# Graph preparation rebuilt on wide bf16 one-hot squares, with the first eight tiles of the first layer fetched beside it

## The chip, the cores and the metric

One core of one Trainium2 chip runs the whole program in one launch. The metric is the device time of one execution in microseconds (us).

## What is computed

Four graph layers follow each other on 10,000 nodes with 512 features; each is added to its input and layer-normalised. The graph has 10,000 edges, sorted by destination. This case is about what is computed from the indices before the first layer, and about that layer's first tiles:

```python
# first layer
msg = jax.nn.relu(x[src] + edge_attr)
agg = jax.ops.segment_sum(msg, dst, num_segments=x.shape[0])
h = jax.nn.relu((x + agg) @ W1 + b1) @ W2 + b2        # then a batch norm of x + h
# second layer: degrees of the sources;  fourth: degrees of the destinations
deg = jax.ops.segment_sum(jnp.ones(row.shape[0], dtype=x.dtype), row, num_segments=n)
# third: segments start at src, counts from dst - src + 1
starts = graph[:, 0]; counts = (graph[:, 1] - graph[:, 0] + 1).astype(input.dtype)
seg_ids = jnp.searchsorted(starts, jnp.arange(n), side='right') - 1
means = segment_sum(input, seg_ids) / counts[:, None]
```

## The kernel before, in words

Nodes are cut into 80 tiles of 128. A block named the preparation (lines 183 to 505) makes all tables from the indices; an all-engine barrier ends it (`end_phase`), and the first layer's block begins (from line 742).

**Preparation.** SyncE loads eight small arrays. VectorE splits source and destination numbers into a high part (tile, 0 to 79) and a low part (place in the tile, 0 to 127), and finds the leaf of a search path for each node (lines 278 to 288). Then comes a loop over the 80 columns of 128 edges, four slots deep: VectorE, ScalarE and GpSimd each write one-hot squares of one column (VectorE lines 304 to 307, ScalarE 232 and 236 as Relu(1 - (x - i)^2), GpSimd 212) and TensorE multiplies "low" by "high" squares, summing the degree of every node in `psS` and `psD` and two leaf tables in f32 in `psL` (464 to 466). Only after the loop are degrees summed to tile counts (474), these to starts of each tile's run of edges (476), and the run is gathered by GpSimd (219). From the run VectorE makes index fields for the message gathers (337 to 379), TensorE turns them (481, 483), VectorE writes `IDX`, `dlA`, `dlB` (385 to 392). Last come the segments: scans over the leaf tables, carries, keys (394 to 449), with TensorE turning small rows between.

**First layer.** A software pipeline in program order on each engine, rounds of four tiles (`pipe`, line 515): GpSimd gathers six pieces for two tiles (`gather`: `gA`, `mA` twice, `gB`, `mB`; line 774) after copying their indices to `slotidx` (789); VectorE adds them (`addA`, `addB`), ScalarE takes the Relu into the high half, VectorE the low half (`lowA`, `lowB`); TensorE sums them by one-hot squares (`sums`, 994 to 997). A round later VectorE adds x (`with_x`), TensorE turns the result (1006), the halves are made (`low_h`), and a further round later come the products with W1 (`first`, 1017) and W2 (`second`, 1027). Before its first round the block loads and splits the weights (746, 937, 831), clears the gather buffers on GpSimd and VectorE (767, 768, 813, 814) and makes `real` and `dlR`.

## Time and profile before

| | |
|---|---|
| median of 3 runs | 1737.16 us (1736.91 to 1742.72) |
| profiled execution | 1736.31 us, its span 1734.5 us |
| granted TensorE clock, mean | 0.942 |
| busy, TensorE / VectorE / ScalarE / GpSimd | 88% / 82% / 55% / 53% |

The profile is one execution. Its slices are fortieths of the span, 43 us each. Instructions are named by engine (PE = TensorE, DVE = VectorE, ACT = ScalarE, POOL = GpSimd, SP = SyncE; PEld = weight load), line and tile.

### The profile page before, as it was taken

Reading aid. Unit: us, or ns where it says so; the run is one execution under the profiler, and the core shown is the slowest. Engines: PE = TensorE matmul, PEld = TensorE weight load, DVE = VectorE, ACT = ScalarE, POOL = GpSimd, SP = SyncE. Lnnn points to the kernel's source line nnn. Section 1 sums busy time; section 2 is a strip of 40 time slices with the busy share of each in tenths; the row PEclk is TensorE's granted clock in tenths of the full one; section 3 lists DMA queues with packets and bytes.
Section 4 is the critical chain, followed back from the end, with each engine's and each line's share of the span. In section 5 each row is a group of like instructions: output and inputs, shape, how many; then the busy total and the mean of one; then the engine's idle time right before and its main releaser. Section 6 shows DMA issues by size and latency. Waiting matters only on the chain. (4 is left out here: it accounts for less than half of the span.)

```text
span 1734.5 us, 33025 instructions
## 1 busy us (share of the span) xinstructions
PE 1521.7 (88%) x6713; PEld 1072.8 (62%) x6713; DVE 1427.7 (82%) x3128; ACT 948.3 (55%) x1894; POOL 923.7 (53%) x1076
## 2 busy tenths in 40 slices
PE   4731699999999999948999997899997999969996
PEld 1310588888888888736887785334333777756553
DVE  7875688888888888549999995799996888848887
ACT  5931345455454545415666665688883333337776
POOL 4625775444455550015655552766532777767773
PEclk9965799999999999968999999999998999989998
DMA  1004474545545452235776673666641111114665
GB/s 45 0 4 150 118 207 139 166 140 150 148 144 164 142 153 60 61 115 182 229 225 214 220 233 123 205 193 190 193 146 39 50 49 49 50 54 147 190 192 173
DMA packets 152322, 236.42 MB, mean 136 GB/s; under 512 B 30371, under 2 KB 61715, under 8 KB 152272
## 3 DMA queue, kind: packets, MB, share of 16 engines
q1 hardware_dynamic: 119568, 169.01, 30.9%
q0 software_dynamic: 32704, 66.86, 13.5%
q8 instruction: 16, 0.26, 0.1%
q14 instruction: 34, 0.28, 0.1%
HBM read 203.18 MB, written 68.20 MB: 156 GB/s over the span
## 5 line engine op out<-in xcount | busy, mean ns | idle before, releaser
L1027 PE MATMUL psU<-w2p,gT 128*128 128x512 f32 x960 | 239.6, 402 | 2.2 <-DVE gT L876 2.2
L1017 PE MATMUL psG<-hT,w1p 128*128 128x512 f32 x960 | 235.1, 398 | 5.4 <-DVE hT L871 5.4
L1306 PE MATMUL n_psU<-wt_parts,n_xT 128*128 128x512 f32 x960 | 235.2, 394 | 0.0
L1017 PEld LDWEIGHTS psG<-hT,w1p 128*128 128x128 f32 x960 | 181.9, 190 | 49.2 <-issue 5.8
L1306 PEld LDWEIGHTS n_psU<-wt_parts,n_xT 128*128 128x128 f32 x960 | 181.8, 189 | 38.1
L1027 PEld LDWEIGHTS psU<-w2p,gT 128*128 128x128 f32 x960 | 177.1, 189 | 41.3 <-DVE gT L876 2.7
L774 POOL DMA_INDIRECT gA<-in_x,slotidx x80 | 92.4, 1155 | 173.7 <-issue 162.8
L1182 POOL TENSOR_TENSOR X<-X,aB 128x512 f32 (+1 forms) x80 | 110.7, 1387 | 138.2 <-DMA X<-d_dram 137.3
L972 ACT ACTIVATE sq<-ds,real 128x512 f32<-128x512 f32 x80 | 58.0, 725 | 125.3 <-DVE ds L884 125.3
L1382 POOL DMA_INDIRECT n_gA<-table,n_idx x80 | 87.0, 1087 | 57.8 <-issue 57.0
L1657 ACT ACTIVATE n_xT<-n_psT 128x512 f32<-128x512 f32 x80 | 47.8, 597 | 115.7 <-PE n_psT L1682 115.7
L1532 PE MATMUL n_psA<-n_gA,n_ohA 128*128 128x512 f32 x160 | 86.8, 625 | 18.9 <-DMA n_gB<-table,n_idx 16.4
L1611 POOL TENSOR_TENSOR X<-n_xn,cl 128x512 f32 (+1 forms) x80 | 102.3, 1279 | 0.4 <-DVE n_xn L1104 0.4
L774 POOL DMA_INDIRECT mA<-in_ea,slotidx x80 | 82.1, 1026 | 24.4 <-issue 24.1
L944 ACT ACTIVATE pA<-mA 128x512 fp32r<-128x512 f32 x80 | 50.3, 629 | 77.7 <-DVE mA L838 77.7
L1773 POOL DMA_INDIRECT n_gA<-table,n_idx x80 | 80.3, 1004 | 22.5 <-issue 17.7
L1219 DVE TENSOR_TENSOR n_x<-n_x,cB 128x512 f32<-128x512 f32 x80 | 84.9, 1061 | 7.8 <-DMA n_x<-in_x 7.8
L1904 PE MATMUL n_psO<-wls,n_aT 128*128 128x512 f32 x160 | 90.5, 650 | 0.0
L1280 ACT ACTIVATE n_h<-n_psU,dis 128x512 f32<-128x512 f32 x80 | 54.9, 686 | 63.3 <-PE n_psU L1306 58.5
L866 DVE TENSOR_TENSOR hs<-psA,xs 128x512 f32<-128x512 f32 x80 | 55.0, 689 | 38.4 <-PE psA L997 18.8
L1264 ACT ACTIVATE n_xn<-X,n_nb,n_rs 128x512 f32 (+1 forms) x80 | 65.1, 814 | 38.6 <-DVE n_nb L1243 38.5
L1540 PE MATMUL n_psF<-X,cB 128*128 (+1 forms) x160 | 82.9, 607 | 3.0 <-ACT X L1504 3.0
(332 smaller groups left out, 3994.9 us busy)
## 6 DMA issues: line engine op xcount, KB each, us to landing
xs<-in_x SPq DMA_DIRECT2D x80, 256.0 KB, 3.8
d_dram<-ds SPq DMA_DIRECT2D x80, 256.0 KB, 3.1
X<-d_dram SPq DMA_DIRECT2D x80, 256.0 KB, 3.6
n_x<-in_x SPq DMA_DIRECT2D x80, 256.0 KB, 3.0
table<-n_h SPq DMA_DIRECT2D x80, 256.0 KB, 3.1
n_y<-table SPq DMA_DIRECT2D x80, 256.0 KB
out_x<-n_xo SPq DMA_DIRECT2D x80, 256.0 KB
n_rid<-rid_dram SPq DMA_DIRECT2D x80, 64.0 KB, 2.9
```

The costliest lines, as they stand in the source:

```text
L774: pool.indirect_dma_start(out=into, out_offset=None, in_=table, in_offset=bass.IndirectOffsetOnAxis(ap=slotidx[:, v, field:field + 1], axi ...
L1017: last_one = mm(psG[m % 2][:, :], w1p[:, i, c, f], hT[:, j, c, :], start=c + i + j == 0, stop=c + i == DC)
L1027: last_one = mm(psU[u % 2][:, :], gT[:, i, c, f], w2p[:, j, c, :], start=c + i + j == 0, stop=c + i == DC)
L1182: nc.gpsimd.tensor_tensor(state(t), state(t), aB[:], ALU.mult).then_inc(da_in, 1)
L1219: V.tensor_tensor(xl[:, u % 2, :], xl[:, u % 2, :], cB[:], ALU.add).then_inc(xc_in, 1)
L1306: last_one = mm(psU[u % 2][:, :], xT[:, u % 2, i, f], wp[:, j, c, :], start=False, stop=c + i == DC)
L1382: pool.indirect_dma_start(out=into, out_offset=None, in_=table, in_offset=bass.IndirectOffsetOnAxis(ap=slotidx[:, c, k, field:field + 1], ...
L1532: mm(psA[u % 4][:, :], ohA[:, u % Q, :], gA[:, u, :], start=True, stop=False)
L1540: mm(psF[:, :], kh[:, u % 2, :], state(t), start=first_one, stop=last_one).then_inc(F_done, 1)
L1611: nc.gpsimd.tensor_tensor(state(t), xn[:, u % 2, :], cl[:], ALU.add).then_inc(X_in, 1)
L1773: pool.indirect_dma_start(out=into, out_offset=None, in_=table, in_offset=bass.IndirectOffsetOnAxis(ap=slotidx[:, c, k, field:field + 1], ...
L1904: mm(psO[u % 4][:, :], aT[:, u % Q, :], ws[:], start=True, stop=True).then_inc(O_done, 1)
```

## The change

- The one-hot squares are made 16 columns (a chunk, `CH`) at a time by one VectorE instruction in bf16, from a wide iota `iota_w` [128, 128, 16] that ScalarE writes, against a row of 16 numbers repeated over all values; the 16 lie innermost. Five chunks replace 80 steps. TensorE reads one column of a chunk with a step of 16 elements.
- The destinations' high squares (`dst_hi`, five chunks, kept) come first, and the tile counts are summed from them alone, so the run's gather and the index fields come ahead of most histogram work. The index casts of the A rows no longer wait for the B rows' transposes.
- Leaf tables in bf16: four weighted copies of the leaf's high square (`leaf_w`: partition plus 1 on ScalarE, column number, high and low part of the count on VectorE) give 4 matmuls of 128 columns for each column of edges, in place of an f32 one of 256.
- Weights, biases and the first eight x tiles are loaded in the preparation, the weights split there; gather buffers are cleared by GpSimd at its start; the first eight tiles' 24 gathers are issued from `IDX` as soon as it is there. The first layer skips them (`q < 2`).
- Reciprocals of the degrees move to the end of VectorE's preparation; VectorE has one short loop of six steps less for the fields.

```diff
-                    for i, (to, of) in enumerate(((sc, src_cols), (dc, dst_cols), (steps, dst_steps), (pth, path),
+                    for i, (to, of) in enumerate(((dc, dst_cols), (sc, src_cols), (steps, dst_steps), (pth, path),
...
+                    sp.dma_start(ds[:], w1.rearrange("(c p) n -> p c n", p=P)).then_inc(w_ld[0], 16)
+                    sp.dma_start(hs[:], w2.rearrange("(c p) n -> p c n", p=P)).then_inc(w_ld[1], 16)
+                    sp.dma_start(b1s[:], b1).then_inc(w_ld[2], 16)
+                    sp.dma_start(bn_in[:], bn_cols).then_inc(w_ld[3], 16)
+                    for t in range(2 * Q):
+                        sp.dma_start(xs[:, t, :], x[rows(t), :]).then_inc(xs_ld[t], 16)
...
-                    pool.wait_ge(ev["parts_in"], 1)
-                    with pool.Fori(0, NT // (2 * SLOTS)) as k:
-                        for h in (0, 1):
-                            c = k * 2 * SLOTS + h * SLOTS
-                            nc.gpsimd.tensor_copy(src_col[:, h, :], part[:, 1, bass.ds(c, SLOTS)]
-                                                  ).then_inc(p_src_col, 1)
-                            pool.wait_ge(p_src_col, k * 2 + h + 1)
-                            for u in range(SLOTS):
-                                pool.wait_ge(p_hot_used, c + u + 1)
-                                pool.nop().then_inc(p_src_seen, 1)
-                                nc.gpsimd.tensor_scalar(hot[:, u, 0, :], iota_h[:], src_col[:, h, u:u + 1], None,
-                                                        ALU.is_equal).then_inc(p_hot_src, 1)
...
+                    nc.gpsimd.iota(column_i[:], [[P, NT]], base=0, channel_multiplier=0).then_inc(p_iota, 1)
+                    for to in (gA, mA, gB, mB):
+                        pool.memset(to[:], 0.0).then_inc(clear, 1)
...
+                    def fetch(into, table, k, field, signal):
+                        pool.indirect_dma_start(
+                            out=into, out_offset=None, in_=table,
+                            in_offset=bass.IndirectOffsetOnAxis(ap=IDX[:, k, field:field + 1], axis=0),
+                            bounds_check=N - 1, oob_is_err=False).then_inc(signal, 16)
+                    pool.wait_ge(clear, 4)
+                    pool.wait_ge(ev["index_A"], 1)
+                    for k in range(Q):
+                        for u in (0, 1):
+                            fetch(gA[:, 2 * k + u, :], x, k, SRC_A + u, gA_ld[2 * k + u])
+                        for u in (0, 1):
+                            fetch(mA[:, 2 * k + u, :], ea, k, EID_A + u, mA_ld[2 * k + u])
+                        if k == 0:
+                            pool.wait_ge(ev["index_B"], 1)
+                        fetch(gB[:, k, :], x, k, SRC_B, gB_ld[k])
+                        fetch(mB[:, k, :], ea, k, EID_B, mB_ld[k])
...
+                    act.wait_ge(p_iota, 1)
+                    nc.scalar.activation(iota_w[:], iota_i[:].rearrange("p (v o) -> p v o", o=1).to_broadcast([P, P, CH]),
+                                         ACT.Copy).then_inc(wide_in, 1)
+
+                    act.wait_ge(src_col_in, 1)
+                    for k in range(NCH):
+                        if k >= 2:
+                            act.wait_ge(lo_used, NCH + k - 1)
+                        for j in range(CH):
+                            c = k * CH + j
+                            nc.scalar.activation(src_hi[:, k % 2, :, j], iota[:, 0:NT], ACT.Square, scale=-1.0,
+                                                 bias=src_hi_col[:, c:c + 1]).then_inc(far_in, 1)
+                        act.wait_ge(far_in, CH * (k + 1))
+                        nc.scalar.activation(src_hi[:, k % 2, :, :], src_hi[:, k % 2, :, :], ACT.Relu, scale=-1.0,
+                                             bias=ones[:, 0:1]).then_inc(src_hi_in, 1)
+                        if k in (2, 3):
+                            of, to, i = ((ds, w1p, 0), (hs, w2p, 1))[k - 2]
+                            act.wait_ge(w_ld[i], 16)
+                            nc.scalar.activation(to[:, 0, :, :], of[:], ACT.Copy).then_inc(w_hi, 1)
+
+                    for k in range(NCH):
+                        act.wait_ge(leaf_hi_in, k + 1)
+                        if k >= 1:
+                            act.wait_ge(lo_used, 2 * NCH + k)
+                        nc.scalar.activation(leaf_w[:, 0, :, :], leaf_hi[:, k % 2, :, :], ACT.Copy,
+                                             scale=pcol1[:, 0:1]).then_inc(leaf_0_in, 1)
...
-                    with dve.Fori(0, NT // SLOTS) as k:
...
-                            V.tensor_scalar(hot[:, u, 1, :], iota_h[:], col(3), None, ALU.is_equal)
-                            V.tensor_scalar(hot_leaf[:, u, 0, 0:NT], iota[:, 0:NT], col(4), None, ALU.is_equal)
-                            for f, by in enumerate((leaf, count)):
-                                last_one = V.tensor_scalar(hot_leaf[:, u, 1 + f, :], iota[:], col(5),
-                                                           by[:, bass.ds(c, 1)], ALU.is_equal, ALU.mult)
-                            last_one.then_inc(p_hot, 1)
...
+                    dve.wait_ge(ld[0], 16)
+                    parts(dc, 2)
+                    dve.wait_ge(wide_in, 1)
+                    for k in range(NCH):
+                        V.tensor_tensor(dst_hi[:, k, :, :], iota_w[:, 0:NT, :], over_values(part_h[:, 2, chunk(k)], NT),
+                                        ALU.is_equal).then_inc(dst_hi_in, 1)
+                    dve.wait_ge(ld[1], 16)
+                    parts(sc, 0)
+                    V.tensor_copy(src_hi_col[:], part_i[:, 0, :]).then_inc(src_col_in, 1)
...
-                    dve.wait_ge(p_sqrt, 2)
-                    step(V.reciprocal(dis1[:], deg[:, 0, :]))
-                    step(V.reciprocal(dis3[:], deg[:, 1, :]))
...
+                    def low_hots(i, field, k):
+                        if i >= 2:
+                            dve.wait_ge(lo_used, i - 1)
+                        V.tensor_tensor(lo[:, i % 2, :, :], iota_w[:], over_values(part_h[:, field, chunk(k)], P),
+                                        ALU.is_equal).then_inc(lo_in, 1)
+                    low_hots(0, 3, 0)
+                    low_hots(1, 3, 1)
+                    for i in (3, 4):
+                        dve.wait_ge(ld[i], 16)
+                    step(V.tensor_tensor(pr[:], pth[:], pr[:], ALU.mult))
 
...
+                    half = slice(0, HALF)
...
+                    step(V.tensor_copy(fld[:, 3:6, HALF:P], fld[:, 3:6, half]))
...
+                    dve.nop().then_inc(ev["index_A"], 1)
+                    dve.wait_ge(ev["fields_turned"], 2)
...
+                    for k in range(2, NCH):
+                        low_hots(k, 3, k)
+                    for k in range(NCH):
+                        low_hots(NCH + k, 1, k)
+                    for k in range(NCH):
+                        if k >= 2:
+                            dve.wait_ge(leaf_1_in, 3 * (k - 1))
+                            dve.wait_ge(leaf_0_in, k - 1)
+                        if k == 0:
+                            dve.wait_ge(lo_used, 2)
+                        V.tensor_tensor(leaf_hi[:, k % 2, :, :], iota_w[:, 0:NT, :],
+                                        over_values(part_h[:, 4, chunk(k)], NT), ALU.is_equal).then_inc(leaf_hi_in, 1)
+                        low_hots(2 * NCH + k, 5, k)
+                        dve.wait_ge(leaf_hi_in, k + 1)
+                        if k >= 1:
+                            dve.wait_ge(lo_used, 2 * NCH + k)
+                        for f in range(3):
+                            V.tensor_tensor(leaf_w[:, 1 + f, :, :], leaf_hi[:, k % 2, :, :],
+                                            over_values(weight[:, f, chunk(k)], NT), ALU.mult).then_inc(leaf_1_in, 1)
+                    for i, (w, of) in enumerate(((w1p, ds), (w2p, hs))):
+                        dve.wait_ge(w_hi, i + 1)
+                        V.tensor_tensor(w[:, 1, :, :], of[:], w[:, 0, :, :], ALU.subtract)
+
+                    dve.wait_ge(ev["degrees_summed"], 1)
+                    V.tensor_scalar(deg[:, 0, :], psS[:, 0:NT], 1.0, None, ALU.add)
...
+                    dve.wait_ge(p_sqrt, 2)
+                    V.reciprocal(dis1[:], deg[:, 0, :])
+                    V.reciprocal(dis3[:], deg[:, 1, :])
...
+                    for k in range(NCH):
+                        pe.wait_ge(dst_hi_in, k + 1)
+                        for j in range(CH):
+                            mm(psX[0:NT, 0:1], dst_hi[:, k, :, j], ones_h[:, 0:1], start=False, stop=False)
+                    hold_open(psX, NT, 1, False).then_inc(ev["tile_counts"], 1)
...
+                    def targets(k):
+                        pe.wait_ge(lo_in, k + 1)
+                        for j in range(CH):
+                            last_one = mm(psD[:, 0:NT], lo[:, k % 2, :, j], dst_hi[:, k, :, j], start=False, stop=False)
+                        last_one.then_inc(lo_used, 1)
+                    targets(0)
+                    targets(1)
...
+                    for k in range(NCH):
+                        i = NCH + k
+                        pe.wait_ge(lo_in, i + 1)
+                        pe.wait_ge(src_hi_in, k + 1)
+                        for j in range(CH):
+                            last_one = mm(psS[:, 0:NT], lo[:, i % 2, :, j], src_hi[:, k % 2, :, j],
+                                          start=False, stop=False)
+                        last_one.then_inc(lo_used, 1)
...
+                    for k in range(NCH):
+                        i = 2 * NCH + k
+                        pe.wait_ge(lo_in, i + 1)
+                        pe.wait_ge(leaf_0_in, k + 1)
+                        pe.wait_ge(leaf_1_in, 3 * (k + 1))
+                        for j in range(CH):
+                            for f in range(4):
+                                o = slice((f // 2) * P, (f // 2 + 1) * P)
+                                last_one = mm(psL[0:NT, o], leaf_w[:, f, :, j], lo[:, i % 2, :, j],
+                                              start=False, stop=False)
+                        last_one.then_inc(lo_used, 1)
+                    hold_open(psL, NT, 2 * P, False).then_inc(ev["leaves_summed"], 1)
...
                     def load(q, v, r, u):
+                        if isinstance(q, int) and q < 2:
+                            return
...
-                    pool.memset(gA[:], 0.0).then_inc(clear, 1)
-                    pool.memset(gB[:], 0.0).then_inc(clear, 1)
...
-                    V.memset(mA[:], 0.0).then_inc(clear, 1)
-                    V.memset(mB[:], 0.0).then_inc(clear, 1)
```

Where the instructions move. First VectorE, from its loop of one-hots (the `TENSOR_SCALAR` rows are one step of 80). Before:

```order
L294 CAST part<-part_i 128x480
L297 UNCONDITIONAL_BRANCH
L297 ISA
L304 ISA
L304 TENSOR_SCALAR hot<-iota_h,part 128x128
L305 ISA
L305 TENSOR_SCALAR hot_leaf<-iota,part 128x80
L307 ISA
L307 TENSOR_SCALAR hot_leaf<-iota,part,leaf 128x128
L307 REGISTER_ALU
L307 TENSOR_SCALAR hot_leaf<-iota,part,count 128x128
```

Now, the end of the leaves (the last two of five chunks, then the weights' low halves and the degrees):

```order
L474 TENSOR_TENSOR dst_hi<-iota_w,part_h 128x1280
L369 TENSOR_TENSOR lo<-iota_w,part_h 128x2048
L481 TENSOR_TENSOR leaf_w<-dst_hi,weight 128x1280 x3
L474 TENSOR_TENSOR dst_hi<-iota_w,part_h 128x1280
L369 TENSOR_TENSOR lo<-iota_w,part_h 128x2048
L481 TENSOR_TENSOR leaf_w<-dst_hi,weight 128x1280 x3
L485 TENSOR_TENSOR w1p<-ds,w1p 128x2048
L485 TENSOR_TENSOR w2p<-hs,w2p 128x2048
L488 TENSOR_SCALAR deg<-psS 128x80
```

Eighty steps of four narrow operations have become wide ones, and the weights' subtraction has come in from the first layer. `leaf_w` has one buffer.

GpSimd, from the run's gather to the first message gathers. Before:

```order
L219 DMA run_i<-in_runs,start_i 80x577
L183 UNCONDITIONAL_BRANCH
L62 ISA
L764 UNCONDITIONAL_BRANCH
...
L767 MEMSET gA 128x4096
L768 MEMSET gB 128x2048
L769 MEMSET S 128x512
L771 TENSOR_LOAD mode_i
L771 ISA x2
L789 COPY slotidx<-IDX 128x6
L774 DMA gA<-in_x,slotidx 128x512 x2
```

Now:

```order
L250 MEMSET gA 128x4096
L250 MEMSET mA 128x4096
L250 MEMSET gB 128x2048
L250 MEMSET mB 128x2048
L255 DMA run_i<-in_runs,start_i 80x577
L260 DMA gA<-in_x,IDX 128x512 x2
L260 DMA mA<-in_ea,IDX 128x512 x2
L260 DMA gB<-in_x,IDX 128x512
L260 DMA mB<-in_ea,IDX 128x512
L260 DMA gA<-in_x,IDX 128x512 x2
```

The clearing stands ahead of the run's gather, and the message gathers (four such groups of six) ahead of the block's end.

ScalarE in the preparation, now:

```order
L279 ACT_TABLE_LOAD
L279 ACTIVATE iota_w<-iota_i 128x2048
L288 ACTIVATE src_hi<-iota,src_hi_col 128x80 x16
L291 ACTIVATE src_hi<-src_hi,ones 128x1280
L288 ACTIVATE src_hi<-iota,src_hi_col 128x80 x16
L291 ACTIVATE src_hi<-src_hi,ones 128x1280
L288 ACTIVATE src_hi<-iota,src_hi_col 128x80 x16
L291 ACTIVATE src_hi<-src_hi,ones 128x1280
L296 ACTIVATE w1p<-ds 128x2048
L288 ACTIVATE src_hi<-iota,src_hi_col 128x80 x16
L291 ACTIVATE src_hi<-src_hi,ones 128x1280
L296 ACTIVATE w2p<-hs 128x2048
```

It keeps the source squares alone (before: source and destination), and the weights' high halves stand between chunks 2, 3 and 4.

## Rows read from the trace of the kernel before

**Rows 1.** The page's slices, busy tenths of TensorE.

```profile
PE   4731699999999999948999997899997999969996
```

**Rows 2.** Table of stretches: us, then busy us and instructions (x) by engine, granted clock.

```profile
0.00:17.00 17.00, 0.53 (x3) 0.23 (x3) 10.15 (x32) 0.23 (x1) 1.00 (x9) 1.00 0.33 113
17.00:102.00 85.00, 61.25 (x323) 27.07 (x323) 74.47 (x320) 82.26 (x246) 54.59 (x100) 0.92 0.00 0
...
108.00:122.30 14.30, 1.65 (x8) 1.33 (x8) 10.83 (x46) 0.00 (x0) 0.00 (x0) 0.50 0.00 0
122.30:138.60 16.30, 3.98 (x21) 2.73 (x21) 10.33 (x40) 0.00 (x0) 0.00 (x0) 0.50 0.01 3
138.60:195.10 56.50, 11.26 (x32) 7.75 (x33) 33.91 (x55) 13.33 (x18) 40.77 (x36) 0.53 0.54 161
...
200.20:250.00 49.80, 49.80 (x234) 40.69 (x233) 41.86 (x74) 25.51 (x41) 37.23 (x37) 1.00 0.60 166
...
300.00:400.00 100.00, 100.00 (x460) 81.53 (x459) 87.14 (x153) 49.73 (x79) 50.26 (x52) 1.00 0.55 160
```

**Rows 3.** Timeline, start of the first layer: start us, length us, instruction, [idle before <-releaser].

```profile
142.13 3.47 DVE L813 MEMSET mA<- 128x4096 f32 x1 [3.60 <-issue]
...
157.27 1.00 POOL L774 DMA_INDIRECT gB<-in_x,slotidx  x1 [0.30 <-issue]
...
158.32 0.69 DVE L838 TENSOR_TENSOR mA<-mA,gA 128x512 f32<-128x512 f32 x1 [4.83 <-DMA mA<-in_ea,slotidx]
159.77 0.69 DVE L853 SCALAR_TENSOR_TENSOR pA<-mA,pA 128x512 fp32r<-128x512 f32 x1 [0.56 <-ACT pA L944]
183.43 1.28 DVE L866 TENSOR_TENSOR hs<-psA,xs 128x512 f32<-128x512 f32 x2
```

**Rows 4.** Timeline of the preparation's chain, a memset, and a small load's time to landing.

```profile
104.67 1.14 POOL L219 DMA_INDIRECT run_i<-in_runs,start_i  x1 [5.82 <-DVE start_i L322]
108.03 0.36 DVE L334 CAST run<-run_i 80x386 f32<-80x386 int32 x1 [1.86 <-DMA run_i<-in_runs,start_i]
...
119.93 0.52 DVE L385 CAST IDX<-psY 128x80 int32<-128x80 f32 x2 [1.21 <-PE psZ L483]
...
122.26 0.42 DVE L394 COPY sg<-psL 80x256 f32<-80x256 f32 x1
...
137.87 0.66 DVE L449 RECIPROCAL rcnt<-psX 128x80 f32<-128x80 f32 x1
...
141.01 3.51 POOL L767 MEMSET gA<- 128x4096 f32 x1 [35.20 <-issue]
...
b1s<-in_b SPq DMA_DIRECT2D x1, 2.0 KB, 7.7
```

**Rows 5.** Timeline, TensorE: loop at full clock, first product at half, transposes at full.

```profile
22.27 0.20 PE L464 MATMUL psS<-hot_high,hot 128*128 128x80 bf16 x1
22.31 0.20 PE L465 MATMUL psD<-hot_high,hot 128*128 128x80 bf16 x1
...
195.11 5.09 PE L1017 MATMUL psG<-hT,w1p 128*128 128x512 f32 x12 [5.43 <-DVE hT L871]
...
302.21 0.60 PE L1006 MATMUL psT<-ident,hs 128*128 128x128 f32 x4
```

**Rows 6.** Timeline: durations of casts, squares and wide f32 operations.

```profile
15.13 0.20 DVE L286 CAST low_i<-low 128x80 int32<-128x80 f32 x1
16.10 0.41 DVE L294 CAST part<-part_i 128x480 f32<-128x480 int32 x1
...
59.74 0.35 ACT L232 ACTIVATE far<-iota,part 128x80 f32<-128x80 f32 x1
60.45 0.60 ACT L232 ACTIVATE far<-iota,part 128x80 f32<-128x80 f32 x2
...
145.34 1.91 ACT L937 ACTIVATE w1p<-ds 128x2048 fp32r<-128x2048 f32 x1 [42.40 <-DMA ds<-in_w]
149.00 2.29 DVE L831 TENSOR_TENSOR w1p<-ds,w1p 128x2048 fp32r<-128x2048 f32 x1
```

More of the change, by code:

```diff
@@ L258, in _ @@
                     V.memset(lrow[:], 0.0)
-                    V.memset(hot[:], 0.0)
+                    V.memset(real[:, 0:N // P], 1.0)
+                    V.memset(dlR[:], -1.0).then_inc(zero_in, 1)
                     dve.wait_ge(p_iota, 4)
                     V.tensor_copy(iota[:], iota_i[:])
-                    V.tensor_copy(iota_h[:], iota_i[:])
                     V.tensor_copy(pcol[:], pcol_i[:])
                     V.tensor_copy(node[:], node_i[:])
-                    step(V.tensor_copy(nodec[:], nodec_i[:]))
+                    step(V.tensor_copy(weight[:, 0, :], column_i[:]))
@@ L391, in _ @@
                         step(V.tensor_copy(IDX[to, :, EID_B], B[to, 1, :, h]))
-                        step(V.tensor_copy(dlB[to, :], B[to, 2, :, h]))
+                    dve.nop().then_inc(ev["index_B"], 1)
+                    step(V.tensor_copy(dlA[:].rearrange(two, u=2), A[:, 2, :, :]))
+                    dve.wait_ge(zero_in, 1)
+                    for h in (0, 1):
+                        to = slice(h * HALF, (h + 1) * HALF)
+                        V.tensor_copy(dlB[to, :], B[to, 2, :, h])
+                        V.tensor_copy(dlR[to, :, h], B[to, 2, :, h])
@@ new lines, in _ @@
+                    step(V.tensor_reduce(low[:], pr[:], AX.X, ALU.max))
+                    dve.wait_ge(ld[5], 16)
+                    step(V.tensor_tensor(pl[:], pth[:], pl[:], ALU.add))
+                    step(V.tensor_reduce(upp[:], pl[:], AX.X, ALU.min))
+                    step(V.tensor_tensor(tmp[:], low[:], upp[:], ALU.is_ge))
+                    step(V.scalar_tensor_tensor(out=low[:], in0=tmp[:], scalar=float(FAR), in1=low[:],
+                                                op0=ALU.mult, op1=ALU.add))
@@ new lines, in _ @@
+                    step(V.tensor_copy(low_i[:], low[:]))
+                    parts(low_i, 4)
+                    for i in (6, 7):
+                        dve.wait_ge(ld[i], 16)
+                    step(V.tensor_tensor(tmp[:], ldst[:], lsrc[:], ALU.subtract))
+                    step(V.tensor_scalar(count[:], tmp[:], 1.0, None, ALU.add))
+                    step(V.tensor_copy(count_i[:, 0, :], count[:]))
+                    V.tensor_scalar(count_i[:, 1, :], count_i[:, 0, :], 7, None, ALU.arith_shift_right)
@@ L469, in _, with hold_open @@
[L469 to L474 removed]
+                    def hold_open(o, m_, w, start):
+                        return mm(o[0:m_, 0:w], zeros_h[:, 0:m_], zeros_h[:, 0:w], start=start, stop=not start)
@@ L1047, in build @@
             end_phase()
+        first_layer.close()
         X = sb(ctx, "X", [P, NT, D])
```

287 lines of the change are left out of this document (131 added, 156 removed).

## The prediction, made before the changed kernel ran

> **What bounds the kernel now.** I first read the 40 slices of the page: TensorE is at 9 tenths for nearly the whole first layer and most of what follows, but not in the first four or five slices of 43 us each [rows 1]. The table of stretches says what these are [rows 2]. From 200 us on TensorE is busy 49.80 of 49.80 us at full clock; what happens later isn't touched and has one length. What can move is the time until then: loads and leaf search (to 17), the loop of 80 histogram steps (17 to 102), the run's gather (102 to 108), fields and indices (108 to 122.3), segments and keys (122.3 to 138.6), and 56.5 us in which the first layer starts (138.6 to 195.1). In the loop ScalarE is busy 82.26 of 85 us, so the squares bound it: two and a Relu in each step. In the last stretch nobody is full: GpSimd, 40.77 us, is the busiest, and VectorE's first addition stands idle 4.83 us for a gather that could only be issued after the barrier, memsets and an index copy [rows 3]. So there are two sums: when the preparation ends (138.5 us, the last reciprocal [rows 4]), and how long after it the first product of the first layer starts (195.11, [rows 5]).
>
> **Part 1, the end of the preparation.** I follow the new order from wait to wait.
>
> *Run gather.* GpSimd now clears four buffers first. One of 4096 columns takes 3.51 us [rows 4], so two of these and two of half the size take 10.6 us, from 1.6 to 12.2. Beside it ScalarE writes the wide iota (2048 columns, 1.91 us by the like copy of weights [rows 6], ready near 5 with the table), VectorE compares five chunks of destinations and TensorE counts them: blocks_in comes near 12 too. The gather is issued at about 12.4. Before, issue to use took 3.4 us (104.67 to 108.03 [rows 4]); now 4 MB of weights and inputs are in flight beside it, where a load of 2 KB took 7.7 us [rows 4]. I take 6, between them: 18.4.
>
> *Indices.* Before, this chain took 11.9 us to the first index cast (108.03 to 119.93 [rows 4]), then 0.5. Six short steps of 0.25 go for one copy (-1.2), and the cast no longer waits for the second three transposes (-0.5). So index_A is at about 29.2 and index_B a little over 1 later, 30.5. The 24 gathers at 1.30 us each (1.00 and 0.30 idle [rows 3]) are issued by 61.
>
> *To the first source chunk.* VectorE then has dlA, dlB, dlR (1.1 us), three operations of 1120 columns at 1.35 (the fourth went ahead of the run), about 13 small ones at 0.27, and four wide one-hots. **Their price isn't in the trace.** Nearest rows: the two-input f32 operation of 2048 columns takes 2.29 us, 1.04 ns a column; one-input casts of 480 and 80 columns take 0.41 and 0.20, 0.52 ns a column [rows 6]. These are the ends. Both read 8 bytes a cycle of 1.04 ns: two f32 inputs once, or one f32 or int32 input twice. A two-input bf16 operation that reads the same 8 bytes does two columns a cycle, so I take the low end, 0.52 ns and 0.07 fixed: 0.73 us for 1280 columns, 1.13 for 2048. (The Trainium skill, VectorE: DVE Perf Modes, the perf-mode tier table, gives 1224 ns for a two-input bf16 operation of 2048 columns against 2293 in f32; the f32 figure agrees with the trace's 2.29, and by its bf16 one a wide one-hot is 1.16, nothing in the sum changes.) That makes 1.1 + 4.0 + 3.5 + 4.5: the first source chunk is there at 43.7 and used by 44.8.
>
> *Sources.* ScalarE has chunks 0 and 1 long ready and stops for a free buffer, so it starts chunk 2 at 44.8. A square starts 0.25 us after the last (0.60 for two, 0.35 for one [rows 6]); 16 are 4.0 us, the Relu of 1280 columns about 1.35 and the wait 0.15, 5.5 a chunk; and two weight copies of 1.85 are put between. 44.8 + 3 x 5.5 + 2 x 1.85 = 65.0, and the first leaf product of ScalarE, 1.35: TensorE begins the leaves at 66.5. VectorE has slack here.
>
> *Leaves.* leaf_w has one buffer, so VectorE's three products (3 x 0.73 + 0.1 = 2.3) and TensorE's 64 matmuls of 128 columns alternate. **The matmul's price** has no row either. Below: a bf16 matmul of 80 columns with new weights follows the last after 0.035 to 0.04 [rows 5], 0.056 for 128 columns. Above: half clock, 12 of 512 columns in 5.09 us [rows 5], is 0.107 for 128; four f32 transposes in 0.60 at full clock also give 0.11. Granted clock was 0.92 in the old loop with TensorE busy 0.7 of the time, 0.50 when it had a few matmuls per 10 us [rows 2]; bursts of 5 us with 2.4 idle lie between. I take 0.08, so 5.3 a burst with its hand-over. Five bursts and four gaps: 26.5 + 9.2 = 35.7, and 0.3 to close: 102.5. The two low weight halves, 2 x 2.21 on VectorE, hide behind the last burst of 5.3; without that cover they'd cost 4.4.
>
> *Tail.* Segments and keys 16.3 us as before (122.26 to 138.53 [rows 4]), then two reciprocals that used to lie in the run's wait, 1.3: **120.1**. The preparation gains 138.5 - 120.1 = 18.4.
>
> **Part 2, the start of the first layer.** The barrier is unchanged (3.60 us idle ahead of VectorE [rows 3]); then one memset, 0.5. Gone from VectorE are 5.3 us of memsets and 4.5 of weights, from GpSimd 5.3 of memsets and the first 24 gathers, which have been in the buffers for 60 us. So VectorE alone bounds the first two rounds. An operation of 512 columns follows the last after 0.60 (two in 1.28 [rows 3]), a one-hot after 0.2 or 0.34: four tiles with their rests are 8.7 us. In round one every low half waits for ScalarE's copy (0.56 idle [rows 3]), four or five times: 11.0. Round two is 8.7 + 8 x 0.60 for inputs and turned halves = 13.6. Sum 3.6 + 0.5 + 11.0 + 13.6 + 0.1 = 28.8 against 56.6: **27.8** gained. Next late could be the gathers of tiles 8 to 15. They're issued as buffers come free, from 5 us into round one, at 9.6 us for two tiles, and TensorE takes 13.7 for two at its steady rate (460 matmuls per 100 us, 32 a tile [rows 2]): they stay ahead.
>
> **Sum.** 18.4 + 27.8 = 46.2. The profiled execution took 1736.3 us (span 1734.5), 0.9 under the median of the runs, so 1690.1; I say **1690**.
>
> **A rule against it.** The rows show TensorE reading only contiguous operands; the new ones step by 16 bf16, 32 bytes, on both sides (`lo[:, k, :, j]`). The trace has no price for that. The Trainium skill, SBUF — State Buffer, section Door 1: The DMA port swizzle, says that "each access that crosses to a new line pays a penalty", with lines of 16 bytes: here every column would. No run here shows it yet; it is the ground for rival B.
>
> **Rivals.**
> A, *wide operations at one column a cycle* (1.04 ns, the high end). For it: no row of two bf16 inputs at double rate. Against: the bytes above, and that the chunk of 16 is laid innermost so that each input is contiguous there. Run gather +2.5, four one-hots before the first source +4.3, three products in four gaps +8.0: preparation at 135, time 1705. Chance 0.13.
> B, *strided reads make TensorE the bound* (the other sign). Price: twice the half-clock time for each matmul, 0.214. The 80 counting matmuls and the target chunks push the first source by 23 us, sources by 2.5, the 320 leaf matmuls by 320 x 0.134 = 43: preparation at 188.6, time 1759, 1.3% slower. It decides from about 0.17 us a matmul, where the 46 us are used up. Half of it, 0.107 throughout, gives 1700 to 1705. For: the rule. Against: nothing in the rows; weight loads and streams have their own pace of one column a clock, and a single penalty cycle is 0.107 at full clock. Chance for the slower end 0.04, for something around 1705 0.08.
> C, *loads collide.* The run gather and the path loads wait for all 4 MB (landing at 25 instead of 18.4): +6.6, 1697. For: the 7.7 us row. Against: the gather is on GpSimd's queue. Chance 0.07.
> D, *the prefetch brings nothing*, since VectorE bounds both rounds or gathers are late anyway: only part 1, 1718, 1.1% faster. Against: the 4.83 us wait and 9.6 us per pair of tiles are in the rows [rows 3], and 60 us lie between the last issue and the use. Chance 0.05.
>
> **How the numbers follow.** Forecast 0.63; A, B, C, D as given (0.13, 0.12, 0.07, 0.05). The forecast's own bounds: matmuls at 0.056 (320 x 0.024 = 7.7 less: 1682) to 0.107 (8.6 more: 1699), run landing 3 us earlier to 2 later. The range takes in A and the middle of B and leaves out the slower end of B and D: 1676 to 1711. Half a per cent, 8.7 us, is what a measurement of this kernel can tell from no change. Faster by over that: all but B's end, and the chance of two rivals together or of one I haven't seen: 0.93. Within: 0.03. Slower: 0.04.
>
> **What would show it.** Right: index casts near 29 to 31; GpSimd's 24 gathers between there and 62; `leaf_w` products 0.75 us, 64 matmuls in 3.6 to 7 us with gaps of 2.3; the preparation's last reciprocal at 112 to 128; the first product of the first layer 29 us after it, and TensorE full from there. Wrong: a bf16 one-hot of 2048 columns at 2.2 us (A); 64 matmuls in 9 us or more at full clock (B); a run cast after 22 (C); VectorE idle for a gather in its first two rounds (D).

## The result, and the profile after

| | before | changed |
|---|---|---|
| median of the runs | 1737.04 us (1736.18 to 1742.72, 4 runs) | 1770.41 us (1768.07 to 1771.54, 4 runs) |
| profiled execution, its span | 1736.3, 1734.5 us | 1768.1, 1766.3 us |
| last reciprocal of the preparation ends | 138.5 us | 198.5 us |
| first product of the first layer | 195.1 us | 226.3 us |

The changed kernel is slower: ratio 1.018 (95% interval 1.016 to 1.021), where I had forecast 1690 us and a range up to 1711. The preparation ends 60.0 us later instead of 18.4 earlier. The first layer starts 27.8 us after it instead of 56.6. Both together put the first product 31.2 us later (226.29 against 195.11 [rows 5]); the span is 31.8 us longer.

The page's slices after, TensorE's busy tenths and its granted clock; they answer to [rows 1]:

```profile
PE   4488489999999999984999999699997999969996
PEclk9999989999999999986999999899998999989999
```

TensorE now looks well used in the third and fourth slices (88 to 177 us), at nine tenths of full clock or more. That is the cost, not a gain. Two rows of the table of stretches (us, then busy us and instructions of PE, PEld, DVE, ACT and POOL, then granted clock, DMA share and GB/s), to be held against [rows 2]:

```profile
100.00:125.00 25.00, 22.45 (x96) 21.22 (x95) 4.17 (x5) 1.36 (x1) 0.00 (x0) 1.00 0.00 1
300.00:400.00 100.00, 100.00 (x464) 81.49 (x463) 87.77 (x154) 49.36 (x79) 50.88 (x51) 1.00 0.52 153
```

From 100 to 125 us TensorE is busy 22.45 us for 96 matmuls, 0.234 us each, while VectorE works 4.17 us and ScalarE 1.36. The last row is the unchanged steady state. Four of the costliest groups up to 200 us (line, engine, operation, out<-in, shape, count | busy us, mean ns | idle before):

```profile
L608 PE MATMUL psL<-lo,leaf_w 128*80 128x128 bf16 x320 | 76.6, 416 | 10.2 <-DVE leaf_w L481 10.2
L369 DVE TENSOR_TENSOR lo<-iota_w,part_h 128x2048 bf16<-128x2048 bf16 x15 | 18.2, 1221 | 24.3 <-PE psS L595 20.2 <-PE psD L574 4.1
L565 PE MATMUL psX<-ones_h,dst_hi 128*80 128x1 bf16 x80 | 12.2, 288 | 11.4 <-DVE dst_hi L347 11.4
L481 DVE TENSOR_TENSOR leaf_w<-dst_hi,weight 128x1280 bf16<-128x1280 bf16 x15 | 11.5, 819 | 55.2 <-PE psL L608 55.2
```

VectorE's wide operations are near their price (1.22 us for 2048 columns, 0.82 for 1280), but VectorE idles 55.2 us for TensorE in the leaf stage. The 80 counting matmuls have one streamed column each and still cost 0.152 us. Picked lines of the timeline of the start (start us, length us, instruction, idle before it and what ended that):

```profile
1.47 3.50 POOL L250 MEMSET gA<- 128x4096 f32 x1
2.10 9.89 DVE L329 CAST iota<-iota_i 128x128 f32<-128x128 int32 x1
2.24 9.82 DVE L331 CAST node<-node_i 80x128 f32<-80x128 int32 x1
4.92 3.50 POOL L250 MEMSET mA<- 128x4096 f32 x1
10.12 1.79 POOL L250 MEMSET mB<- 128x2048 f32 x1
13.37 3.76 DVE L347 TENSOR_TENSOR dst_hi<-iota_w,part_h 128x1280 bf16<-128x1280 bf16 x5
14.25 12.16 PE L565 MATMUL psX<-ones_h,dst_hi 128*80 128x1 bf16 x80 [11.42 <-DVE dst_hi L347]
26.58 0.15 DVE L357 COPY cntc<-psX 80x1 f32<-80x1 f32 x1 [8.29 <-PE psX L558]
28.25 4.16 POOL L255 DMA_INDIRECT run_i<-in_runs,start_i  x1 [16.34 <-DVE start_i L362]
34.62 0.36 DVE L378 CAST run<-run_i 80x386 f32<-80x386 int32 x1 [3.14 <-DMA run_i<-in_runs,start_i]
```

VectorE's three small casts, side by side in its pipeline, last 9.8 us and end together, just when GpSimd's four clears end (10.12 + 1.79). Before, with no clear beside them, they took 0.13 to 0.20 us; one of them:

```profile
2.45 0.15 DVE L261 CAST iota<-iota_i 128x128 f32<-128x128 int32 x1
```

Then come the counting matmuls, and a gather whose issue takes 4.16 us where it took 1.14 before. Picked lines of the rest of the way to the first layer:

```profile
44.88 0.52 DVE L429 CAST IDX<-psY 128x80 int32<-128x80 f32 x2 [0.81 <-PE psY L582]
56.52 7.55 PE L574 MATMUL psD<-dst_hi,lo 128*128 128x80 bf16 x48 [11.28 <-DVE lo L369]
66.56 4.08 ACT L288 ACTIVATE src_hi<-iota,src_hi_col 128x80 bf16<-128x80 f32 x11 [34.43 <-PE psS L595]
94.01 15.30 PE L608 MATMUL psL<-lo,leaf_w 128*80 128x128 bf16 x64
111.86 15.32 PE L608 MATMUL psL<-lo,leaf_w 128*80 128x128 bf16 x64 [2.55 <-DVE leaf_w L481]
181.03 0.42 DVE L493 COPY sg<-psL 80x256 f32<-80x256 f32 x1 [10.91 <-PE psL L558]
197.91 0.59 DVE L551 RECIPROCAL dis<-deg 128x80 f32<-128x80 f32 x1
226.29 2.07 PE L1124 MATMUL psG<-hT,w1p 128*128 128x512 f32 x4 [4.46 <-DVE hT L983]
```

Five bursts of 64 leaf matmuls, 15.3 us each, with gaps of 2.55 us, fill 94 to 181 us.

### The profile page after: what moved, and what is told of

Its sections match the earlier page's. It is cut to its first block and busy times, and to the rows that moved or that the text cites. A ratio compares the mean times of both kernels' runs of the same rounds, so it can differ in the third digit from the quotient of the medians.

```text
span 1766.3 us, 31736 instructions
## 1 busy us (share of the span) xinstructions
PE 1574.6 (89%) x6953; PEld 1150.4 (65%) x6953; DVE 1393.2 (79%) x2847; ACT 911.1 (52%) x1741; POOL 879.5 (50%) x974
## 5 line engine op out<-in xcount | busy, mean ns | idle before, releaser
L891 POOL DMA_INDIRECT gA<-in_x,slotidx x72 | 82.7, 1149 | 186.9 <-DVE pA L965 172.1
L608 PE MATMUL psL<-lo,leaf_w 128*80 128x128 bf16 x320 | 76.6, 416 | 10.2 <-DVE leaf_w L481 10.2
```

What stands on the lines that cost most here:

```text
L891: pool.indirect_dma_start(out=into, out_offset=None, in_=table, in_offset=bass.IndirectOffsetOnAxis(ap=slotidx[:, v, field:field + 1], axi ...
```

## The experiments

All ratios are against the kernel before, run on the same chip. Three chips were used for the experiments: one for e1 to e4, one for e5 to e8, one for e9 to e12; the kernel before took 1733.5, 1739.2 and 1735.0 us on them. So medians are compared only within a group, ratios across. "Preparation" is the end of the last reciprocal, read from one profiled execution of each kernel. One of e5's four executions took 3925.7 us; its ratio leaves that one out, and why it was so long isn't known. e11 and e12 were executed once each, so the table has no ratio for them; they are read by their timelines.

| | ratio (95%) | median us | preparation |
|---|---|---|---|
| changed kernel | 1.018 (1.016 to 1.021) | 1770.4 | 198.5 |
| e1, 8 innermost | 1.020 (1.018 to 1.021) | 1767.5 | 197.6 |
| e5, 4 innermost | 0.985 (0.984 to 0.987) | 1714.1 | 143.6 |
| e2, 2 innermost | 0.978 (0.975 to 0.980) | 1695.1 | 127.3 |
| e3, values innermost | 0.990 (0.988 to 0.991) | 1715.6 | 146.8 |
| e4, clears late | 1.016 (1.014 to 1.018) | 1763.5 | 194.6 |
| e6, e2 and e4 | 0.973 (0.971 to 0.975) | 1693.3 | 123.6 |
| e7, e6 without the early gathers | 0.985 (0.984 to 0.987) | 1713.8 | 120.5 |
| e8, e6 with two leaf buffers | 0.967 (0.965 to 0.968) | 1680.5 | 111.1 |
| e9, e8 with a free way for the run | 0.967 (0.965 to 0.969) | 1676.1 | 106.9 |
| e10, e9 with VectorE held back | 0.965 (0.963 to 0.966) | 1672.7 | 105.4 |
| e11, pairs on the low side only | one execution | 1741.2 | 170.5 |
| e12, pairs on the other side only | one execution | 1747.6 | 179.5 |

### The step with which TensorE reads: e1, e5, e2, e3

The edit is the same in all four, with W = 8, 4, 2, 1. The wide operations keep their 1280 and 2048 columns; only the order inside a chunk changes:

```diff
-            lo = sb(s, "lo", [P, 2, P, CH], BF16)
+            lo = sb(s, "lo", [P, 2, CH // W, P, W], BF16)
...
-                return cols.rearrange("p (o c) -> p o c", o=1).to_broadcast([P, values, CH])
+                return cols.rearrange("p (g o c) -> p g o c", o=1, c=W).to_broadcast([P, CH // W, values, W])
...
-   lo[:, i % 2, :, j]
+   lo[:, i % 2, j // W, :, j % W]
```

> Only the layout of the one-hots changes: 8 columns innermost instead of 16, so that TensorE steps by 16 bytes instead of 32 (the wide operations keep their sizes). Theory S (TensorE pays for every column whose address lies on another 16-byte line than the last): every column still lies on a line of its own, so nothing changes: 64 leaf matmuls in 15.3 us, 0.24 us each, 1770 us. Rival L (the price grows with the distance stepped): about half of the surplus goes, 0.15 us each, leaves 28 us shorter, 1742 us. Rival M (the price is that of 80-column weights against 128 moving columns and has nothing to do with steps): 0.24 us, here and in every other layout.

> Two columns innermost, TensorE steps by 4 bytes, four columns to a 16-byte line. Theory S: a quarter of the surplus over the 0.056 us of contiguous columns stays: 0.056 + 0.18/4 = 0.10 us a leaf matmul, 6.5 us a burst instead of 15.3; counting matmuls stop bounding, sources 1 us shorter a chunk: leaves -45, start -5, 1770 - 50 = 1715 to 1720, if VectorE keeps two columns a cycle with pairs innermost. Rival C (any step other than one element is slow): 0.23 us a matmul as now, 1770. Rival M: 0.24 us, 1770. If VectorE falls to one column a cycle (1.35 us instead of 0.76 for 1280 columns), 10 us are to be added to each.

> Values innermost: TensorE reads contiguous columns, VectorE's broadcast operand steps by zero innermost. Theories S, L and C: a leaf matmul costs 0.056 to 0.08 us, a burst of 64 4 to 5 us. VectorE: 2.2 us for 2048 columns and 1.35 for 1280 (one column a cycle), so the gaps between bursts are 4.1 instead of 2.5. Leaves 42 us instead of 87, start -5, squares 0.25 instead of 0.36 us, wide operations before the sources +4: 1770 - 50 = 1720 (rival A's price of the prediction, without strides). Rival M: a leaf matmul stays at 0.24 us, 1775 us or more.

> Four columns innermost, TensorE steps by 8 bytes. Steps of 16 and 32 bytes cost 0.235 us a leaf matmul, steps of 2 and 4 bytes 0.06 at full clock. Theory S2 (what counts is how many bytes lie between one column and the next beyond 4 or 8: a read takes as many beats as the step needs up to 16 bytes): half of the full surplus, 0.12 us a leaf matmul, a burst of 64 7.7 us, near 1712. Rival T (a threshold: any step up to some size is free, any beyond pays all): either 0.06 us and about 1695, or 0.235 us and about 1767.

A burst of e1, two bursts and two stretches of e2, then a burst of e5, and a group and a stretch of e3:

```profile
164.83 15.04 PE L609 MATMUL psL<-lo,leaf_w 128*80 128x128 bf16 x64 [2.55 <-DVE leaf_w L482]
```

```profile
75.81 5.99 PE L609 MATMUL psL<-lo,leaf_w 128*80 128x128 bf16 x64
98.47 3.81 PE L609 MATMUL psL<-lo,leaf_w 128*80 128x128 bf16 x64 [2.55 <-DVE leaf_w L482]
76.00:81.00 5.00, 5.00 (x53) 5.00 (x52) 1.10 (x1) 0.00 (x0) 0.00 (x0) 0.55 0.00 0
98.60:102.00 3.40, 3.40 (x62) 3.40 (x61) 1.60 (x2) 0.00 (x0) 0.00 (x0) 1.00 0.03 5
```

```profile
87.98 7.68 PE L609 MATMUL psL<-lo,leaf_w 128*80 128x128 bf16 x64 [2.55 <-DVE leaf_w L482]
```

```profile
L370 DVE TENSOR_TENSOR lo<-iota_w,part_h 128x2048 bf16<-128x2048 bf16 x15 | 33.7, 2286 | 5.2 <-PE psS L596 5.2
84.50:89.50 5.00, 5.00 (x66) 4.87 (x64) 2.89 (x2) 0.00 (x0) 1.26 (x2) 1.00 0.22 68
```

At full clock a leaf matmul costs 0.239 us with a step of 32 bytes (15.30 / 64), 0.235 with 16 (e1's five bursts of 15.04), 0.060 with 4 and 0.076 contiguous (66 in 5.00 us). With 8 bytes it costs 0.120; all of e5's bursts last 7.68 us, at a granted clock between 0.71 and 0.78. Only the layout differs, so the step is the cause, and rival M falls. The price doubles from 4 to 8 and from 8 to 16 bytes and then stays: theory S2, not T. Rival C falls as well, since pairs cost nothing extra, and L too, since halving 32 to 16 gave nothing. S was right in kind, but it had put e2 at 0.10, and e2 came out at 1695 us where 1715 to 1720 was expected.

The Trainium skill (SBUF — State Buffer, Door 1: The DMA port swizzle) has lines of 16 bytes and asks for at least two hits in a line for full bandwidth. The runs agree that a line for every column is the worst, whatever lies between, but they differ on the rest: with two columns to a line (step 8) the price is still double, and only with four (step 4) is nothing left.

e3 answers rival A of the prediction. With the values innermost VectorE's second operand repeats one element, and 2048 columns take 2.29 us, 1280 take 1.49: 1.04 ns for each further column, the high end of the prediction. Pairs innermost keep two columns in that time (1.23 us for 2048) as well as TensorE's rate. Between the preparations of e3 and e2 lie 19.5 us: 8.6 before the leaves begin, 8.0 in four gaps of 4.55 instead of 2.55 us, and 3.0 in the bursts (27.0 against 24.0 us in sum), which belong to TensorE and not to VectorE's rate.

### Which side pays: e11, e12

A second wide iota lets the low one-hots and the others have different W (2 and 16, then 16 and 2).

> As the changed kernel, with only the low one-hots as pairs (a second wide iota): in the leaf stage the streamed operand steps by 4 bytes and the weights of 80 columns by 32, in the degree stage the weights of 128 columns by 4 bytes and the streamed operand of 80 columns by 32. Theory W (each side pays 1.84 ns a column for itself, the slower side sets the pace): a leaf matmul 80 x 1.84 = 0.15 us instead of 0.235, counting matmuls and target matmuls 0.15 as now. Rival V (only the streamed side matters): a leaf matmul 0.06 to 0.08 us. Rival U (only the weights matter): 0.235.

> The reverse of e11: low one-hots with a step of 32 bytes, all other one-hots as pairs. Leaf stage: weights of 80 columns by 4 bytes, streamed 128 columns by 32. Degree stage: weights of 128 columns by 32 bytes, streamed 80 columns by 4. Theory W: a leaf matmul 128 x 1.84 = 0.235 us as now; counting matmuls 0.07; target matmuls 0.235 if weights of 128 columns pay the same a column. Theory W' (weights of 128 columns load in a faster way): target matmuls below 0.15. Rival U: leaf matmul 0.06 to 0.08.

A burst of e11, then the target matmuls, a burst and a stretch of e12:

```profile
105.81 9.83 PE L614 MATMUL psL<-lo,leaf_w 128*80 128x128 bf16 x64 [2.55 <-DVE leaf_w L487]
```

```profile
22.48 2.42 PE L580 MATMUL psD<-dst_hi,lo 128*128 128x80 bf16 x32 [1.94 <-DVE lo L375]
94.01 15.04 PE L614 MATMUL psL<-lo,leaf_w 128*80 128x128 bf16 x64 [2.55 <-DVE leaf_w L487]
92.00:109.00 17.00, 14.99 (x64) 10.50 (x64) 3.73 (x5) 0.92 (x1) 0.00 (x0) 0.50 0.00 1
```

With only the 80-column weights strided a leaf matmul costs 9.83 / 64 = 0.154 us; with only the 128 streamed columns strided, 0.235. That is 1.9 and 1.84 ns a column, and the slower side sets the pace: theory W. U and V fall. Weights of 128 columns are no such burden: strided by 32 bytes they give 0.076 us a target matmul (2.42 / 32), where 80 at that rate would be 0.15, so W' holds. And e12's 0.235 us stands at half clock (granted 0.50 in all five bursts), e1's 0.235 and the changed kernel's 0.239 at full: this price doesn't follow TensorE's clock.

### GpSimd's clears: e4, e6

```diff
-                    for to in (gA, mA, gB, mB):
-                        pool.memset(to[:], 0.0).then_inc(clear, 1)
+                    pool.memset(gB[:], 0.0).then_inc(clear, 1)
+                    pool.wait_ge(dst_hi_in, 1)
+                    pool.memset(mB[:], 0.0).then_inc(clear, 1)
                     pool.wait_ge(ev["blocks_in"], 1)
...
+                    for to in (gA, mA):
+                        pool.memset(to[:], 0.0).then_inc(clear, 1)
```

> Only GpSimd's four clears are moved: one of 2048 columns stays first, the second waits for VectorE's first comparison, the two of 4096 columns come behind the issue of the run's gather. Theory P (GpSimd's clears keep VectorE's copies from running, the three casts of 9.8 us each end with the last clear): the casts end by 4, comparisons and the counting matmuls start 9 us earlier, run cast near 26 instead of 34.6, all the rest earlier by 8 to 9: 1770.4 - 8.5 = 1762. Rival Q (the casts wait for something else, such as loads or the wide iota on ScalarE): they still take 9.8 us, 1770. Rival R: the late clears block the chain behind the run's gather instead (the two last 7 us), gain 2 us or nothing.

> The two mends together: pairs innermost and GpSimd's clears late. Theory (the strides and the blocked casts are two separate losses on one path): VectorE's first comparison at 4.7 us instead of 13.4; the late clears again hold up the cast of the run, so about 7 of the 8.6 us arrive: 1695 - 7 = 1688. Rival R2 (with the counting matmuls no longer in the way there is less cover and the cast of the run is held up longer): 1690 to 1693.

Picked lines of e4's timeline:

```profile
1.47 1.79 POOL L249 MEMSET gB<- 128x2048 f32 x1
2.10 1.25 DVE L331 CAST iota<-iota_i 128x128 f32<-128x128 int32 x1
4.72 3.77 DVE L349 TENSOR_TENSOR dst_hi<-iota_w,part_h 128x1280 bf16<-128x1280 bf16 x5
5.60 1.81 POOL L251 MEMSET mB<- 128x2048 f32 x1 [2.34 <-DVE dst_hi L349]
23.77 3.54 POOL L259 MEMSET gA<- 128x4096 f32 x1
25.89 5.09 DVE L380 CAST run<-run_i 80x386 f32<-80x386 int32 x1 [3.06 <-DMA run_i<-in_runs,start_i]
```

Theory P holds, and rival Q falls: with one clear ahead the cast ends when that clear ends. The comparisons start 8.65 us earlier (4.72 against 13.37). R is partly true: the run's cast, now beside the late clears, takes 5.09 us instead of 0.36 and ends with them (the last clear ends at 30.76), so that 3.9 us of 8.65 arrive at the end of the preparation. For the whole run no gain is shown: the intervals of the two ratios, 1.018 and 1.016, overlap. The two-input comparisons aren't hindered by a clear, nor the clear by them (1.81 us against 1.79). The Trainium skill (SBUF — State Buffer, Who interferes with whom) has VectorE and GpSimd share a port pair that copies, casts and operations with a scalar may take for their whole length while the other side blocks fully, and that an operation of two tensors takes only against GpSimd's reads. This case agrees: casts that took 0.13 to 0.20 us last 9.8 us, comparisons are untouched. In e6 the preparation is 3.7 us shorter than in e2, again short of the 7 expected: the comparisons start 8.65 us earlier, but the run lands late, for a reason that the next section finds.

### Where the rest of the run's way goes: e9, e10

In e6 the gather is issued at 12.9 us but landed only at 22.5:

```profile
22.46 1.84 DVE L381 CAST run<-run_i 80x386 f32<-80x386 int32 x1 [6.30 <-DMA run_i<-in_runs,start_i]
```

e9 lets ScalarE clear the two large buffers and has SP wait for the run before it loads weights and inputs; e10 has VectorE wait for a signal that stands behind the gather in GpSimd's queue.

> As e8_two_leaf_buffers, with two edits on the way of the run's gather: ScalarE, which is idle then, clears the two large buffers instead of GpSimd, and the loads of weights and inputs are issued only when the run has landed. In e6 and e8 the gather was issued at 12.9 us and landed at 22.5 to 22.9, just as the 6 MB of loads ended, where before it took 3.4 us. Theory (the loads hold the run up, rival C of the prediction): the run lands 2 us after its issue ends, near 19, its cast takes 0.36 us again: 4 to 5 us earlier, 1680.5 - 4.5 = 1676 on the same chip. Rival (the three path tables, loaded first, hold it up as well): 1 to 2 us.

> As e9_run_first, and VectorE waits with its wide one-hots until GpSimd has issued the run's gather. The issue took 4.16 us in every version of the new order, 1.14 before; it ends 1 us after VectorE's two one-hots of 2048 columns and the product of 1120 columns. Theory (an operation of VectorE with two inputs keeps GpSimd from reading its indices): the issue takes 1.1 us and the run lands 3 us earlier than in e9; the one-hots, 1.4 us later, are hidden: 3 us less than e9. Rival (the issue is slow because it is the first of the program, code or descriptors being fetched): 4.16 us still, and up to 1 us more than e9 in all.

Timeline of e9, then of e10, of e3, and a stretch of e4:

```profile
12.94 4.16 POOL L262 DMA_INDIRECT run_i<-in_runs,start_i  x1 [5.52 <-DVE start_i L373]
14.84 1.31 DVE L386 TENSOR_TENSOR pr<-pth,pr 128x1120 f32<-128x1120 int32 x1
19.44 0.36 DVE L389 CAST run<-run_i 80x386 f32<-80x386 int32 x1 [3.29 <-DMA run_i<-in_runs,start_i]
```

```profile
12.75 2.36 DVE L382 TENSOR_TENSOR lo<-iota_w,part_h 128x2048 bf16<-128x2048 bf16 x2
12.94 1.97 POOL L263 DMA_INDIRECT run_i<-in_runs,start_i  x1 [5.53 <-DVE start_i L375]
17.59 0.36 DVE L392 CAST run<-run_i 80x386 f32<-80x386 int32 x1 [1.25 <-DMA run_i<-in_runs,start_i]
```

```profile
23.60 6.30 POOL L256 DMA_INDIRECT run_i<-in_runs,start_i  x1 [11.69 <-DVE start_i L363]
27.64 1.31 DVE L376 TENSOR_TENSOR pr<-pth,pr 128x1120 f32<-128x1120 int32 x1
```

```profile
20.00:23.00 3.00, 2.49 (x17) 2.41 (x18) 2.82 (x3) 2.97 (x7) 3.00 (x1) 1.00 0.02 5
```

The run's cast starts 3.4 us earlier than in e8 (19.44 against 22.88) and the preparation ends 4.2 us earlier. For the whole run no gain is shown: both ratios are 0.967, and the two medians come from different chips. e9 has two edits, and e4 tells them apart. There the two large clears stand behind the issue as in e6, but the loads are in by then (DMA share 0.02 from 20 to 23 us), and the cast starts 2.1 us after the issue's end (19.60 + 4.16, then 25.89), as in e9 (2.3 us), where it is 5.4 us in e6. So the late landing is the loads' doing, and the clears only lengthen the cast.

In e10 the signal came before the issue had really begun, and VectorE started only 0.18 us later. That alone cut the issue from 4.16 to 1.97 us, and the rival that it is always slow the first time falls. What the issue waits for can be read from its end. In the changed kernel, e9 and e3 it ends 0.93 to 0.95 us after VectorE's product of 1120 columns (e9: 17.10 against 16.15; e3: 29.90 against 28.95), so that e3's slower one-hots make it 6.30 us long, and not 4.16 as my expectation for e10 said of every version. In e10 it ends 0.94 us after the first of the two one-hots (14.91 against 12.75 + 1.22). So VectorE's two-input operations hold the issue, in a chain one behind the other, as e10's theory had it; why it slips in behind the first one-hot in e10, and not elsewhere, stays open. The 1.1 us expected weren't reached; I didn't try a wait that holds VectorE until the issue's end. The preparation is 1.5 us shorter than e9's, and the ratios overlap.

### The prefetch, and the gaps: e7, e8

e7 drops the 24 early fetches and lets the first layer's pipe issue them (`if isinstance(q, int) and q < 2: return` is removed). e8 gives the odd chunks' leaf products the room of `dst_hi[:, 2:5]` and `src_hi[:, 1]`, which nobody reads any more.

> As e6_pairs_clears, but the 24 gathers of the first eight tiles are issued in the first layer again, with the index copies; clears, inputs and weights stay ahead. Theory: the start of the first layer (last reciprocal to first product) goes back from 27.8 us towards 56.6, less the memsets and weights that stay ahead: VectorE's first addition waits for the first gathers (index copy, two issues and a landing, some 6 us after the barrier), and GpSimd issues 24 gathers at 1.3 = 31 us: plus 15 to 25 us against e6. Rival D of the prediction (the prefetch brings nothing, since VectorE bounds both rounds): within 3 us of e6.

> As e6_pairs_clears, with a second buffer for the leaf products (in the room of three target chunks and one source chunk that nobody reads any more). Theory (TensorE and VectorE alternate in the leaf stage, four gaps of 2.55 us): the gaps go, the stage is bound by VectorE's 4.6 us a chunk (three products, one-hot of 1280 and of 2048) or by TensorE's 3.8 to 6: minus 8 to 10 us against e6, about 1679. Rival (the weight halves and VectorE's work that hid in the bursts take the gaps' place, or the clock falls to half so that bursts last 6 us): minus 2 to 5.

Timeline of e7, then of e8:

```profile
131.13 0.69 DVE L942 TENSOR_TENSOR mA<-mA,gA 128x512 f32<-128x512 f32 x1 [7.79 <-DMA mA<-in_ea,slotidx]
140.65 0.69 DVE L942 TENSOR_TENSOR mA<-mA,gA 128x512 f32<-128x512 f32 x1 [3.40 <-DMA mA<-in_ea,slotidx]
```

```profile
88.81 3.83 PE L614 MATMUL psL<-lo,leaf_w 128*80 128x128 bf16 x64 [0.25 <-DVE leaf_w L487]
```

Without the prefetch VectorE waits 7.79 us for the first gathers and 3.40 for the third tile's; e7 is 20.4 us slower than e6, on the same chip: rival D is out. With two buffers the gaps shrink from 2.55 to 0.25 us or less, which is 9.7 us; the preparation shrinks by 12.5 and the run by 12.8, more than the 8 to 10 expected. The bursts became shorter too, 20.1 us in sum against 24.5: the granted clock is 1.00 in four of e8's five, and 0.68 to 0.81 in four of e6's.

## Why the prediction was wrong

Predicted and measured ends of each stage, in us:

| stage | predicted | measured | error added |
|---|---|---|---|
| cast of the run | 18.4 | 34.62 | +16.2 |
| ScalarE starts source chunk 2 | 44.8 | 66.56 | +5.5 |
| leaves begin | 66.5 | 94.01 | +5.8 |
| leaves summed | 102.5 | 181.03 | +51.0 |
| preparation | 120.1 | 198.5 | -0.1 |
| first product | 148.9 | 226.29 | -1.0 |

The sum is +77.4 us; 1690.1 + 77.4 is 1767.5, and the profiled execution took 1768.1. So hardly anything behind the first product is missing, and the failed steps can be named.

- **"I take 0.08" for a leaf matmul** is the step that failed. It was bounded by 0.056 and 0.107, both from rows with contiguous operands. It cost 0.239: 320 x 0.159 = 50.9 of the 51.0 us. For contiguous and paired columns the 0.08 was good (0.060 to 0.094). Rival B was this mechanism; it was given 0.04, at a price (0.214) a tenth too low. Its deciding point of 0.17 wasn't tested by itself: e11, with 0.154 in the leaves and the casts still blocked, took 1741.2 us in its one execution against 1735.0 before, so it had gained nothing by then. The reason against it, one penalty cycle at most, was an argument about TensorE's clock, and e12 beside e1 shows that the price doesn't depend on that.
- **"VectorE compares five chunks and TensorE counts them: blocks_in comes near 12"** failed twice. The clears were read as GpSimd's own 10.6 us, beside VectorE's work; they block its casts (9.8 us), and the first comparison starts at 13.37 (e4: 4.72). And the counting matmuls took 12.16 us instead of hiding behind the comparisons (e2: 5.49, 6.7 us less). Together they moved the issue from 12.4 to 28.25. From issue to cast 6.4 us passed, 6 predicted, though 3 of it is the slow issue.
- **Source chunk 2.** The chain of indices and small operations was right within half a microsecond (10.3 us from cast to index, 10.8 predicted). What came on top is the 48 target matmuls (7.55 us) and the first source chunks in the buffers' way, at 0.15 us each.
- **Sources.** A square into a strided output starts 0.36 us after the last, not 0.25 (5.77 for 16); with pairs it is 0.26 (4.16). Three chunks make 5.3 of the 5.8 us.
- **VectorE's wide operations** came at 0.82 and 1.22 us, against 0.73 and 1.13: two columns a cycle, right. **The tail** took 17.5 us, 17.6 predicted.
- **Part 2, the start of the first layer,** took 27.8 us, 28.8 predicted. The gain of 28.8 is there, and e7 shows the gathers to be worth 19 of it (47.0 us in e7, 27.8 in e6).
- **C, loads collide:** not in the changed kernel, where the gather is late enough: the run's cast starts 2.2 us after the issue's end. In e6 it is true (5.4 us), and e9 takes it away (2.3 us). My 0.07 had the right mechanism for a kernel without the two other faults.

With pairs and the clears moved (e6) the preparation ends at 123.6 us, 3.5 later than the 120.1 forecast, and the time is 1693.3. The design was sound; the layout and the place of the clears were not.

## What to carry to other kernels

A layout that makes one engine's operations wide is read by another: before choosing it, price the step in bytes with which TensorE reads weights and streamed columns, or keep that step at 4 bytes. A layout of pairs innermost gives VectorE its double rate and TensorE its full one. A memset that GpSimd does "beside" VectorE's casts is not beside them: put it beside operations of two tensors, or on ScalarE. And when a bound comes from rows whose operands differ in kind from the new ones, it is no bound; the slow end needs to stay open, and more of the chance belongs there.

## What was unexpected of the hardware

- TensorE's price for a step is the same at either clock: 0.235 us a leaf matmul at 1.00 (e1, a step of 16 bytes) and at 0.50 (e12, 32 bytes). With cheap reads the clock sets it: 0.060 at 1.00, 0.094 in e2's first burst at 0.55.
- Weights of 80 columns cost 0.152 us when strided, weights of 128 columns at most 0.076.
- Contiguous columns were not the cheapest: 0.076 us against 0.060 for pairs, both at full clock; the counting matmuls show the same (1.23 for 16 in e3, 5.49 for 80 in e2, 0.077 and 0.069). Why stays open.
- ScalarE's writes pay for a step too, but later and less: 16 squares took 4.14 us contiguous, 4.16 at a step of 4 bytes, 4.25 at 8, 6.04 at 16 and 5.77 at 32.
- The issue of the same indirect DMA by GpSimd took 1.14, 1.97, 4.16 or 6.30 us. In the three longer cases (e10, e9, e3) it ended 0.94 or 0.95 us after a two-input operation of VectorE; in the shortest VectorE was at a reciprocal (before, 104.67 us).
